# A graph transformer layer on 8 cores: attention units regrouped into whole steps, and the last context put behind the first FF product

## What was changed

A step now holds the max unit of five units ahead and a score unit back to back, then the fills of the step, then the context of the step before. There are 32 steps from 0, with seven steps of fills and first max units ahead of them. Fills are re-dealt over the steps, most of them whole or in two parts. ScalarE reads every finished fill in its own step, ahead of the exponentials, and copies the raw context of a pair one step after its last score unit. The feed-forward stage starts at the step after the last score unit: its first product is issued before the last context, and it uses the banks of the other score slot. The two correction rounds of K and Q fills (low part of the weights, low part of x) change places in all but the first pair. The loads of the bias tiles, of x and of the weights, and GpSimd's lags, are restated in the new steps.

```diff
@@ -42,14 +42,17 @@
 GROUPS = [(b, pair) for b in range(B) for pair in range(PAIRS)]
 M_UNITS = [("M", b, pair, i) for b, pair in GROUPS for i in range(QT)]
 X_UNITS = [("X", b, pair, i) for b, pair in GROUPS for i in range(KC)]
-M_BEFORE = [QT, QT + 1, QT + 2, QT + 4]
-M_AHEAD = QT + 2
-UNITS = []
-for x_no, x_unit in enumerate(X_UNITS):
-    m_done = len(UNITS) - x_no
-    UNITS += M_UNITS[m_done:M_BEFORE[x_no] if x_no < len(M_BEFORE) else x_no + M_AHEAD] + [x_unit]
+M_AHEAD = QT + 1
+LAST_STEP = len(X_UNITS)
+
+
+def units_at(s):
+    return M_UNITS[max(s + M_AHEAD, 0):max(s + M_AHEAD + 1, 0)] + (X_UNITS[s:s + 1] if s >= 0 else [])
+
+
+STEP_OF = {unit: s for s in range(-M_AHEAD, LAST_STEP) for unit in units_at(s)}
+UNITS = list(STEP_OF)
 AT_UNIT = {unit: u for u, unit in enumerate(UNITS)}
-LAST_UNIT = len(UNITS)
 
 
 def xs(b, pair, kc):
@@ -58,47 +61,42 @@
 
 
 
-FIRST = -3
-SPREAD = {("K", 0, 0): (-3, -3, -3), ("Q", 0, 0): (-2, -2, -2), ("V", 0, 0): (-1, -1, 0), ("K", 1, 0): (1, 1, 2),
-          ("Q", 1, 0): (2, 2, 3), ("C", 0, 0): (3,), ("V", 1, 0): (4, 4, 4), ("V", 2, 0): (5, 5, 6), ("V", 3, 0): (6, 7, 7),
-          ("K", 2, 0): (8, 8, 8), ("Q", 2, 0): (9, 9, 10), ("K", 3, 0): (11, 12, 13), ("C", 1, 0): (12,),
-          ("Q", 3, 0): (13, 14, 15), ("V", 0, 1): (16, 16, 17), ("N", 0, 0): (17,), ("K", 0, 1): (18, 18, 19),
-          ("C", 2, 0): (19,), ("Q", 0, 1): (20, 20, 21), ("V", 1, 1): (22, 22, 23), ("K", 1, 1): (24, 24, 25),
-          ("N", 1, 0): (26,), ("C", 3, 0): (27,), ("Q", 1, 1): (27, 28, 28), ("G", 0, 0): (29,), ("V", 2, 1): (29, 30, 30),
-          ("V", 3, 1): (31, 31, 32), ("K", 2, 1): (33, 33, 34), ("N", 2, 0): (34,), ("C", 0, 1): (35,),
-          ("Q", 2, 1): (36, 36, 37), ("G", 1, 0): (38,), ("K", 3, 1): (39, 39, 40), ("N", 3, 0): (42,),
-          ("Q", 3, 1): (41, 41, 42), ("C", 1, 1): (43,), ("G", 2, 0): (44,), ("W", 0, 0): (45, 45, 46),
-          ("W", 1, 0): (47, 47, 48), ("W", 2, 0): (49, 49, 50), ("N", 0, 1): (50,), ("W", 3, 0): (51, 51, 52),
-          ("C", 2, 1): (51,), ("N", 1, 1): (58,), ("C", 3, 1): (58,), ("T", 0, 0): (59,), ("G", 0, 1): (60,),
-          ("T", 1, 0): (61,), ("T", 2, 0): (63,), ("N", 2, 1): (65,), ("G", 1, 1): (66,), ("N", 3, 1): (69,),
-          ("G", 2, 1): (71,)}
+FIRST = -7
+SPREAD = {("K", 0, 0): (-7, -7, -7), ("Q", 0, 0): (-6, -6, -6), ("V", 0, 0): (-6, -6, -5), ("K", 1, 0): (-4, -4, -4),
+          ("Q", 1, 0): (-3, -3, -3), ("V", 1, 0): (-2, -2, -2), ("C", 0, 0): (-1,), ("V", 2, 0): (-1, -1, -1),
+          ("K", 2, 0): (0, 0, 0), ("Q", 2, 0): (1, 1, 1), ("V", 3, 0): (2, 2, 2), ("C", 1, 0): (3,), ("K", 3, 0): (3, 3, 4),
+          ("Q", 3, 0): (4, 5, 5), ("N", 0, 0): (6,), ("V", 0, 1): (6, 6, 7), ("C", 2, 0): (7,), ("K", 0, 1): (7, 8, 8),
+          ("Q", 0, 1): (9, 9, 9), ("N", 1, 0): (10,), ("V", 1, 1): (10, 10, 11), ("C", 3, 0): (11,), ("K", 1, 1): (11, 12, 12),
+          ("G", 0, 0): (12,), ("Q", 1, 1): (13, 13, 14), ("N", 2, 0): (14,), ("V", 2, 1): (14, 15, 15), ("C", 0, 1): (15,),
+          ("K", 2, 1): (16, 16, 16), ("N", 3, 0): (17,), ("Q", 2, 1): (17, 17, 17), ("V", 3, 1): (18, 18, 18),
+          ("C", 1, 1): (19,), ("G", 1, 0): (19,), ("G", 2, 0): (19,), ("K", 3, 1): (20, 20, 20), ("Q", 3, 1): (21, 21, 21),
+          ("N", 0, 1): (22,), ("W", 0, 0): (22, 22, 23), ("C", 2, 1): (23,), ("W", 1, 0): (23, 24, 24), ("W", 2, 0): (24, 25, 25),
+          ("N", 1, 1): (25,), ("W", 3, 0): (26, 26, 26), ("C", 3, 1): (26,), ("G", 0, 1): (28,), ("T", 0, 0): (30,), ("N", 2, 1): (30,),
+          ("T", 1, 0): (31,), ("T", 2, 0): (31,), ("G", 1, 1): (32,), ("N", 3, 1): (33,), ("G", 2, 1): (35,)}
 FILLS = list(SPREAD)
 STEP = {work: steps[-1] for work, steps in SPREAD.items()}
 
 
-READ_AT = {work: s + (work[0] not in "CN") for work, s in STEP.items()}
-LO_AT = READ_AT | {("Q", 0, 0): 0}
+LO_AT = {work: s + (work[0] in "KQ") for work, s in STEP.items()}
 FREE_AT = {work: s + (2 if work[0] == "W" else 1) for work, s in LO_AT.items()}
 
 
 BANKS, BANK, FREE = 3, {}, [FIRST - 3, FIRST - 2, FIRST - 1]
 for work, steps in SPREAD.items():
-    BANK[work] = min(range(BANKS if steps[0] < LAST_UNIT else BANKS - 1), key=lambda k: FREE[k])
+    BANK[work] = min(range(BANKS if steps[0] < LAST_STEP else BANKS - 1), key=lambda k: FREE[k])
     assert FREE[BANK[work]] <= steps[0], (work, FREE)
     FREE[BANK[work]] = FREE_AT[work]
-CTX_LAG = 3
 
 WARM_UP = 8
 
 
-RAW_LAG = 4
-FF_FIRST = LAST_UNIT + RAW_LAG
+FF_FIRST = LAST_STEP
 LAST = FF_FIRST + FC
-X_SPLIT = {(1, 0): 8, (1, 1): 9, (1, 2): 10}
+X_SPLIT = {(1, 0): 1, (1, 1): 2, (1, 2): 3}
 PROB_SLOTS = 3
 
 GAMMA_BY_POOL = ((0, 0), (0, 1), (0, 2))
-GAMMA_LAG = 5
+GAMMA_LAG = 2
 
 
 RAW = 2
@@ -108,9 +106,9 @@
 W1_COLS = PIECE // DC
 W2_ROWS = PIECE // D
 
-W_SPLIT = {s: i for i, s in enumerate([47, 49, 52, 54, 56, 59] + [FF_FIRST + f for f in (2, 3, 5, 6, 8, 9)])}
-LOAD_AHEAD = 3
-WO_HI, WO_LO = 5, 8
+W_SPLIT = {s: i for i, s in enumerate([22, 24, 25, 28, FF_FIRST, FF_FIRST + 1] + [FF_FIRST + f for f in (2, 3, 5, 6, 8, 9)])}
+LOAD_AHEAD = 2
+WO_HI, WO_LO = 0, 1
 NEAR = 3
 
 
@@ -171,9 +169,9 @@
         score_ps = [[ps(f"score_ps{slot}_{h}") for h in range(2)] for slot in range(2)]
         ctx_ps = ps("ctx_ps")
         fill_ps = [ps(f"fill_ps{i}") for i in range(BANKS)]
-        hT_ps, up_ps, down_ps = score_ps[0], score_ps[1] + fill_ps[2:], [ctx_ps] + fill_ps[:2]
-
-        wo_ps = fill_ps[:2] + score_ps[0]
+        hT_ps, up_ps, down_ps = score_ps[1], score_ps[0] + fill_ps[2:], [ctx_ps] + fill_ps[:2]
+
+        wo_ps = fill_ps[:2] + score_ps[1]
 
         zeroed, ident_ready, ones_ready = sem("zeroed"), sem("ident_ready"), sem("ones_ready")
         pads_zeroed = sem("pads_zeroed")
...
@@ -524,11 +522,7 @@
             act.wait_ge(qk_bias_loaded, 64)
 
             def step(s):
-                for tt in range(QT):
-                    if s == STEP["W", tt, 0] + 2:
-                        square(0, tt, fill_ps[BANK["W", tt, 0]])
-
-                for kind, i, b, bank in banks_to_read(s, READ_AT):
+                for kind, i, b, bank in banks_to_read(s, STEP):
                     if kind in "QK":
                         whole, col = (q_hi, bqs) if kind == "Q" else (k_hi, bks)
                         if kind == "Q" and (i, b) == (0, 0):
@@ -557,20 +551,23 @@
                         transposed(b, i, bank)
                 for i in HI_SPLITS.get(s, ()):
                     split_hi(i)
+                for c in range(DC):
+                    if X_SPLIT[1, c] == s:
+                        split_x(1, c)
+
+                if 0 <= s < LAST_STEP:
+                    slot = s % PROB_SLOTS
+                    for h in range(2):
+                        act.wait_ge(scores_read, 2 * AT_UNIT[X_UNITS[s]] + h + 1)
+                        act.activation(probs[:, slot, h, :], probs[:, slot, h, :], ACT.Exp).then_inc(exp_done, 1)
                 for g, b, pair in groups_at(s):
                     act.wait_ge(ctx_done, KC * (g + 1))
                     if g >= 2:
                         act.wait_ge(norm_done, g - 1)
                     act.activation(ctx_raw[:, g % 2, :], ctx_ps[:], ACT.Copy).then_inc(raw_ready, 1)
-                for c in range(DC):
-                    if X_SPLIT[1, c] == s:
-                        split_x(1, c)
-
-                if 0 <= s < LAST_UNIT and UNITS[s][0] == "X":
-                    slot = xs(*UNITS[s][1:]) % PROB_SLOTS
-                    for h in range(2):
-                        act.wait_ge(scores_read, 2 * s + h + 1)
-                        act.activation(probs[:, slot, h, :], probs[:, slot, h, :], ACT.Exp).then_inc(exp_done, 1)
+                for tt in range(QT):
+                    if s == STEP["W", tt, 0] + 1:
+                        square(0, tt, fill_ps[BANK["W", tt, 0]])
                 if s in W_SPLIT:
                     ff_split_hi(W_SPLIT[s])
 
@@ -665,8 +662,8 @@
             dve.wait_ge(bq_scaled, 1)
 
             def step(s):
-                if 0 <= s < LAST_UNIT:
-                    kind, b, pair, i = UNITS[s]
+                for unit in units_at(s):
+                    (kind, b, pair, i), u = unit, AT_UNIT[unit]
                     g = group(b, pair)
                     if kind == "M":
                         dve.wait_ge(adj_q_loaded[i], 16 * (b + 1))
@@ -674,8 +671,8 @@
 
                             dve.wait_ge(max_done, g - 1)
                         for h in range(2):
-                            dve.wait_ge(scores_ready, 2 * s + h + 1)
-                            dve.tensor_tensor_reduce(out=score_ps[s % 2][h][:], in0=score_ps[s % 2][h][:], in1=adj_q[:, i, :],
+                            dve.wait_ge(scores_ready, 2 * u + h + 1)
+                            dve.tensor_tensor_reduce(out=score_ps[u % 2][h][:], in0=score_ps[u % 2][h][:], in1=adj_q[:, i, :],
                                                      scale=-1.0, scalar=BIG, op0=ALU.add, op1=ALU.min,
```

(51 more changed lines are left out.)

## The program it belongs to

```python
q, k, v = split_heads(x @ wq + bq), split_heads(x @ wk + bk), split_heads(x @ wv + bv)
scores = jnp.einsum('bhqd,bhkd->bhqk', q, k) * scaling
scores = scores + attn_bias[:, None, :, :]          # attn_bias is adj
attn = jax.nn.softmax(scores, axis=-1)
ctx = jnp.einsum('bhij,bhjd->bhid', attn, v)
ctx = ctx.transpose(0, 2, 1, 3).reshape(b, n, d)
attn_out = ctx @ wo + bo
x = _rmsnorm(x + attn_out, alpha1, gamma1)
ff = jax.nn.silu(x @ w1 + b1) @ w2 + b2
x = _rmsnorm(x + ff, alpha2, gamma2)
...
return _layernorm(x_in + x)
```

## Where the time went without the edit

| | |
|---|---|
| median of 3 runs | 298.2 us |
| the profiled execution | 296.62 us |
| span of its slowest core (core 1) | 294.8 us; the eight cores 288.0 to 294.8 |
| granted TensorE clock, core 1 | 0.962 of full |
| TensorE busy | 271.6 us (92%) |
| VectorE busy | 196.9 us (67%) |
| ScalarE busy | 122.3 us (41%) |
| GpSimd busy | 76.3 us (26%) |

### One profiled run, no edit

The page is one execution under the profiler, slowest core; times in us unless marked ns, Lnnn a source line. Parts: engine busy times, 40 slices in busy tenths (PEclk is TensorE's granted clock), DMA queues, the critical chain, the costliest instruction groups (busy, mean ns, idle before and its releaser), DMA issues. The chain is left out here.

```text
span 294.8 us, 3641 instructions; the slowest of 8 cores (288.0 to 294.8 us)
## 1 busy us (share of the span) xinstructions
PE 271.6 (92%) x1304; PEld 187.3 (64%) x1304; DVE 196.9 (67%) x392; ACT 122.3 (41%) x217; POOL 76.3 (26%) x98
## 2 busy tenths in 40 slices
PE   6689799999999999999969799999999997999991
PEld 5345564555545555556525248889999985889990
DVE  4366557786676587786899635889724659953544
ACT  4240654434544353466664836552311122341211
POOL 3010149010100342006284350007535247500000
PEclk9966999999999999999988979999999998999998
DMA  6794003001210240121113400440140004000011
GB/s 162 195 337 151 3 0 83 27 0 37 71 38 0 71 131 23 26 81 56 53 53 108 153 10 0 107 136 0 33 129 27 29 27 135 0 0 2 27 42 38
DMA packets 13857, 19.17 MB, mean 65 GB/s; under 512 B 1824, under 2 KB 10528, under 8 KB 13840
## 3 DMA queue, kind: packets, MB, share of 16 engines
q1 hardware_dynamic: 13216, 16.78, 19.2%
q0 software_dynamic: 624, 2.17, 2.5%
HBM read 17.38 MB, written 1.57 MB: 64 GB/s over the span
## 5 line engine op out<-in xcount | busy, mean ns | idle before, releaser
L688 DVE TENSOR_TENSOR probs<-score_ps,adj_k 128x512 f32<-128x512 f32 x64 | 41.1, 684 | 28.3 <-PE score_ps L863 26.2
L573 ACT ACTIVATE probs<-probs 128x512 f32<-128x512 f32 x64 | 39.1, 631 | 38.8 <-DVE probs L688 38.8
L678 DVE CUSTOM_DVE_ANT_0 score_ps<-score_ps,adj_q 128x512 f32<-128x512 f32 x64 | 43.0, 713 | 11.4 <-PE score_ps L863 11.3
L877 PE MATMUL ctx_ps<-probs,values 128*64 128x512 f32 x128 | 36.0, 645 | 2.1 <-ACT ctx_raw L564 2.1
L407 POOL TENSOR_TENSOR values<-values,gamma_b 128x384 f32<-128x384 f32 x8 | 8.2, 1023 | 82.5 <-ACT values L542 82.5
L717 DVE CAST acth<-act_f 128x512 fp32r<-128x512 f32 x24 | 15.1, 628 | 7.8 <-ACT act_f L581 7.7
L938 PE MATMUL fill_ps<-w2h,acth 128*128 128x384 f32 x60 | 20.2, 337 | 0.0
L938 PE MATMUL fill_ps<-w2h,actl 128*128 128x384 f32 x60 | 20.1, 335 | 0.0
L938 PE MATMUL fill_ps<-w2l,acth 128*128 128x384 f32 x60 | 20.1, 334 | 0.0
L719 DVE TENSOR_TENSOR actl<-act_f,acth 128x512 fp32r<-128x512 f32 x24 | 19.4, 808 | 0.8
L863 PE MATMUL score_ps<-q_hi,k_hi 49*128 49x512 f32 x64 | 16.3, 504 | 3.9 <-DVE probs L688 2.6
(11 more groups left out here) (156 smaller groups left out, 579.6 us busy)
## 6 DMA issues: line engine op xcount, KB each, us to landing
raw_ff<-in_L_gnn_w_dram SPq DMA_DIRECT2D x12, 384.0 KB, 3.5
adj_q<-in_adj_dram SPq DMA_DIRECT2D x8, 256.0 KB, 5.5
adj_k<-in_adjT_dram SPq DMA_DIRECT2D x8, 256.0 KB, 6.5
x_in<-in_xT_dram SPq DMA_DIRECT2D x6, 256.0 KB, 7.6
x_res<-in_x_dram POOLq DMA_DIRECT2D x2, 768.0 KB, 5.2
x_res<-in_x_dram SPq DMA_DIRECT2D x2, 768.0 KB, 4.8
out_dram<-h_rows SPq DMA_DIRECT2D x8, 192.0 KB, 1.9
x_res<-in_L_gnn_wv_dram SPq DMA_DIRECT2D x1, 576.0 KB, 8.9
```

The costliest lines, as they stand in the source:

```text
L573: act.activation(probs[:, slot, h, :], probs[:, slot, h, :], ACT.Exp).then_inc(exp_done, 1)
L678: dve.tensor_tensor_reduce(out=score_ps[s % 2][h][:], in0=score_ps[s % 2][h][:], in1=adj_q[:, i, :], scale=-1.0, scalar=BIG, op0=ALU.add, ...
L688: dve.tensor_tensor(probs[:, x_no % PROB_SLOTS, h, :], score_ps[s % 2][h][:], adj_k[:, i, :], ALU.add)\
L877: last = pe.matmul(ctx_ps[HALF * h:HALF * (h + 1), :], values[:, b, kc, 2 * pair + h, :], probs[:, x_no % PROB_SLOTS, h, :], start=(kc == ...
```

## On the chip

Faster: a run takes 6.8% less time than it did.

The changed kernel took 278.05 us (median of 4 runs, 277.0 to 279.12) against 298.14 us for the kernel before on the same chip (4 runs). The ratio is 0.9325, with a 95% interval of 0.9287 to 0.9364: 20.1 us less. The forecast was 289 us.

What follows compares the result with a forecast made beforehand. TensorE was taken to bound the kernel where the change acts. Fewer blocks (5.4 + 2.4 us) and attention's end (3 us) gave 10.8 us, less 2 us of new waits: 298.2 - 9 = 289 us, 281 to 297 eight times in ten.

Steps and rivals of the forecast that it cites:

- What bounds the kernel: Mid-attention, 50 to 75 us: TensorE busy without a gap, VectorE 72%; only shortening TensorE's queue or its waits counts.
- The price of a lone block: TensorE's attention queue: standing alone costs 0.1 to 0.2 us; 27 max units joined save 5.4 us, 16 fill parts 2.4.
- The start of attention: Weight-loading start: order of fills and waits is kept, so nothing was counted.
- The clock: No term for it; eight contexts at attention's end taking 3.13 us instead of 2.16 were counted with the wait there.
- The end of attention: Raw-copy wait of 1.79 us and slow contexts behind it: one-step lag and earlier FF product save 3 us.
- New waits: Each step: VectorE's two max and two score evictions in a row, ScalarE's fill before exponentials; 2 us taken off the gain.

## Review

### Why the prediction was wrong, though the mechanism it priced was right

The main cause of the 20.1 us is the new order of TensorE's work in attention, and it acts in two ways. First, the same matmuls stand in 39 fewer blocks of one kind of work, which cut TensorE's own queue, counted at full clock, from 155.2 to 145.9 us: 9.3 us. Second, waits in attention fell by 5.5 us, nearly all at its two ends, and 6.2 us of half clock went too, most of it behind those waits: 11.7 us. The forecast had the first and some of the waits, and left out the clock.

The price of a block is shown by a run: with the fills of each step split around the score unit, 49 more blocks and few new waits, the kernel took 291.8 us instead of 278.05, 10.2 us of it more queue at full clock, 0.21 us a block. With only the score unit moved behind the fills of its step it took 293.8 us. That is not its share of the gain, since VectorE still read the score unit ahead of the fills and TensorE's fills waited for it (waits in attention 10.3 us instead of 5.0); it shows that where a score tile stands also matters by whom it holds up. That part of the waits and the half clock belong together is shown by a run in which the kernel before kept its 175 blocks and had two of its gaps eased: half clock fell by 2.8 us and the time by about 3 us.

Point by point:

- **What bounds the kernel.** TensorE was named, with VectorE at 72% of a stretch in which TensorE had no gap. Right for mid-attention: VectorE then rose to 82% (20.62 of 25 us) and TensorE still had no gap there.
- **The price of a lone block.** The forecast took 0.20 us for each of 27 max units joined to a score unit and 0.15 us for 16 fill parts, 7.8 us. The traces show 9.3 us of queue for 39 fewer blocks: 4.5 us in scores where 5.4 was forecast, 2.8 us in fills where it was 2.4, and 2.0 us in transposes, which had no term. The mechanism was right and the size nearly so. The Trainium skill, TensorEngine Tiling (Array Packing), section "Key Properties", says that a change of tiling mode drains TensorE; the trace agrees in that scores on 49 rows between fills on 128 x 128 cost 0.1 us on the way in and 0.1 us on the way out. That the drain is the whole of the price is not shown: from transposes to an FF product, both on 128 x 128, the second start also came after 0.31 us instead of 0.23.
- **The start of attention, counted as nothing. This step failed.** The forecast counted nothing there because the fills kept their order; it did not ask what stands between a result and its use. Before, the transposes of the first maxima waited 0.79 us for VectorE and the first score unit 1.38 us for ScalarE's copy, with nothing between the two, and on six of eight cores the clock fell to half between 26 and 30 us (core 5: mean 0.66 from 25 to 35 us, 34 matmuls in ten us). Now a value projection stands ahead of the transposes and another behind them: no wait, full clock, 54 matmuls. Between 25 and 40 us this was worth 2.0 us of waits and 2.2 us of half clock. The kernel before, core 5:

```profile
24.84 0.62 PE L830 MATMUL fill_ps<-ident,neg_max 128*65 128x128 f32 x4 [0.79 <-DVE neg_max L678]
26.84 0.79 PE L863 MATMUL score_ps<-q_hi,k_hi 49*128 49x512 f32 x2 [1.38 <-ACT q_hi L549]
```

- **The clock, which had no term of its own. This step failed, and was the largest miss.** The forecast allowed 1 us, for eight contexts on one core that took 3.13 us instead of 2.16, and put them down to the wait, not to the clock. The mean granted clock of every core was known (0.959 to 0.977) and was not read as time: in attention 7.0 us were lost at half clock, 1.2 instead of 2.4 GHz, and after the change 0.9 us. A gain of 6.2 us, 5.6 us of it at the start and the end of attention.
- **The end of attention, forecast at 3 us.** The wait of 1.79 us for the raw copy shrank to 0.79 us, and the slow contexts behind it went. But the larger hole, near 145 us, was in the same trace and not in the sum: 2.08 and 0.34 us of waits and then 6.8 us at half clock on core 5. Behind 140 us waits fell by 3.5 us and half clock by 3.4 us, 6.9 us where 3 were forecast. The FF product ahead of the last context is a small part: with the context put back first the kernel took 279.9 us, and the wait that came back was 0.76 us.
- **New waits, forecast at 2 us against the change.** In mid-attention, between 40 and 140 us, they grew by only 0.6 us; the longest is 0.57 us for an exponential. The 3.1 us given back came after attention instead, in the stage for which nothing was counted: 119.5 us before and 120.3 us after, with 2.28 us of its work moved out. Most of it is waits, which rose there from 3.4 to 5.6 us: transposes of h waited for its rows 0.5 us before and 1.8 us after (means of eight cores), a wait of 0.6 us for the context rows is new, and waits for ScalarE's results rose by 0.3 us. Half clock rose by 0.2 us. The last 0.6 us was not traced.

Together: 9.3 + 6.2 + 5.5 - 3.1 = 17.9 us of mean span, where 7.8 + 3 - 2 = 8.8 were forecast. The direction was right, the size less than half of it, and the time lay below the range of 281 to 297 us.

What stays open is what makes the clock fall. In the kernel before, a wait of 2.08 us near 145 us was followed by half clock on all eight cores, on two of them with no second wait marked, on the others behind a second one of 0.35 us. Two waits of 0.79 and 1.38 us, 2 us apart from start to start, came with it on six of eight. A single wait of 1.60 us put into the changed kernel was followed by it on two of eight, one of 0.95 us on none, and the kernel with late score units, with waits of up to 1.3 us, lost no clock in attention after 30 us. So the 6.2 us of half clock are read from the traces, and 2.8 us of them were shown by an edit: with two gaps of the kernel before eased the time went from 297.5 to 294.7 us, while the sum of its waits stayed.

### What to carry to other kernels

Count how often TensorE changes between kinds of matmul (row groups, column groups, full tiles) and put those of a kind together: in this kernel a change cost 0.21 us even where the engine showed no gap, so that "busy" hides it. When a queue is reordered, ask of each result what now stands between it and the engine that needs it, since late score tiles cost 5.3 us in waits here, as much as the 5.2 us by which score units themselves took longer. And read the mean granted clock of each core as time: (1 - granted clock) summed over attention was 7.0 us, of which 6.2 went with a better order.

### What the runs showed that was not expected

- A busy TensorE can be 8% faster at the same clock: 293 matmuls between 60 and 120 us before, 318 after, on core 5, with 0.24 and 0.25 us idle (the mix of work differs, and a few records can be missing; over all of attention the queue at full clock shrank by 6%).
- VectorE's scaling of h (two SBUF inputs and a column) took 2.07 us beside a GpSimd subtraction and 0.61 us without it; its score evictions from PSUM did not stretch (two took 1.28 us beside a GpSimd subtraction at 152.02 us on core 1). With the subtraction one step sooner it took 0.61 us.
- In one execution the same 1.60 us wait was followed by half clock for about 3 us on core 6 and by none on core 0.
